# Rounding of the experts' weights on ScalarE in place of VectorE, with new rank tables

## The diff under test

ScalarE writes the eight rounded copies, each with a `Copy` activation; VectorE writes the eight differences as before. The rank tables of all engines are new. The diff, cut to the tables' rows of the first stage and the moved code:

```diff
     "act": {
-        "uth": ((0, 12, 37, 81),), "dtBC": ((1, 15, 43, 86),), "sp_abs": ((2, 17, 46, 91),),
-        "sp_pos": ((3, 19, 48, 89),), "sp_exp": ((4, 23, 49, 98),), "zn": ((5, 9, 40, 79),),
-        "sp_log": ((6, 27, 66, 102),), "zth": ((7, 20, 50, 97),),
-        "dA": ((8, 36, 78, 126), (10, 38, 80, 129), (11, 39, 83, 132), (13, 42, 85, 135), (14, 45, 90, 138), (16, 47,
...
+        "uth": ((0, 15, 47, 90),), "dtBC": ((1, 18, 50, 95),),
+        "experts_hi": ((2,), (3,), (4,), (5,), (21,), (28,), (30,), (44,)), "sp_abs": ((6, 23, 54, 100),),
+        "sp_pos": ((7, 25, 56, 99),), "zn": ((8, 12, 32, 84),), "sp_exp": ((9, 27, 55, 105),),
+        "zth": ((10, 29, 65, 107),), "sp_log": ((11, 36, 74, 111),),
+        "dA": ((13, 45, 83, 133), (14, 46, 86, 141), (16, 48, 88, 143), (17, 49, 92, 146), (19, 52, 94, 149), (20,
...
     "dve": {
-        "u": ((0, 27, 66, 127),), "experts_hi": ((1,), (3,), (4,), (5,), (6,), (9,), (16,), (17,)),
-        "experts_lo": ((2,), (7,), (10,), (12,), (13,), (14,), (23,), (28,)), "g_stats": ((8, 11, 19, 61),),
-        "delta": ((15, 47, 103, 155),), "gate": ((18, 37, 83, 151),),
...
+        "u": ((0, 14, 56, 119),), "experts_lo": ((1,), (4,), (5,), (7,), (36,), (61,), (62,), (65,)),
+        "g_stats": ((2, 3, 9, 49),), "gate": ((6, 28, 84, 143),), "delta": ((8, 37, 96, 164),),
...
-        "gated": ((62, 123, 197, 280),), "m_stats": ((65, 70, 126, 136, 204, 224, 283, 285),),
...
+        "gated": ((53, 114, 190, 274),), "m_stats": ((57, 60, 120, 135, 193, 212, 275, 279),),
...
@@ -630,6 +634,11 @@
+                for k in range(PIECES):
+                    if at("experts_hi", k) == 0:
+                        act.wait_ge(experts_in, 16)
+                        fn(expert_piece(ew_hi_r, k), expert_piece(ew_raw, k), ACT.Copy).then_inc(experts_hi, 1)
+
@@ -779,10 +784,6 @@
-                for k in range(PIECES):
-                    if at("experts_hi", k) == 0:
-                        dve.wait_ge(experts_in, 16)
-                        v.tensor_copy(expert_piece(ew_hi_r, k), expert_piece(ew_raw, k)).then_inc(experts_hi, 1)
                 for k in range(PIECES):
                     if at("experts_lo", k) == 0:
                         dve.wait_ge(experts_hi, k + 1)
```

More of the change, by code:

```diff
@@ L64 @@
         "x": ((0,),), "BC_rows": ((1, 6, 13, 17),),
-        "BC": ((2, 8, 14, 19), (4, 9, 15, 20), (5, 11, 16, 21), (7, 12, 18, 22)), "late": ((3,),),
-        "eb_rows": ((10,),), "store": ((23, 24, 25, 26, 27, 28, 29, 30),),
+        "BC": ((2, 8, 14, 19), (4, 9, 15, 20), (5, 11, 16, 21), (7, 12, 18, 23)), "late": ((3,),),
+        "eb_rows": ((10,),), "store": ((22, 24, 25, 26, 27, 28, 29, 30),),
     },
     "pool": {
-        "g_rstd": ((0, 1, 19, 27),), "du": ((2, 16, 45, 76),),
-        "dBu": ((3, 21, 50, 81), (4, 22, 51, 83), (5, 23, 52, 87), (6, 26, 56, 89), (7, 28, 59, 90), (8, 29, 60, 94),
[4 rows of a table removed]
@@ L75 @@
-        "esum": ((38, 57, 75, 92, 109, 122, 132, 140), (40, 58, 78, 95, 111, 124, 133, 141)),
-        "ynw": ((46, 64, 88, 105, 119, 129, 135, 144),), "yrms": ((47, 65, 91, 106, 118, 131, 137, 145),),
-        "a_rstd": ((54, 73, 98, 110, 125, 134, 139, 146),), "b_rstd": ((61, 85, 108, 117, 130, 138, 143, 147),),
+        "g_rstd": ((0, 1, 7, 28),), "du": ((2, 17, 45, 79),),
+        "dBu": ((3, 21, 47, 83), (4, 22, 49, 84), (5, 23, 51, 89), (6, 24, 53, 90), (8, 27, 57, 93), (9, 29, 60, 96),
[4 rows of a table added]
+        "esum": ((36, 55, 75, 91, 108, 121, 131, 139), (38, 59, 78, 94, 109, 123, 132, 141)),
@@ L78 @@
+        "ynw": ((50, 65, 87, 103, 118, 126, 140, 144),), "yrms": ((52, 66, 86, 105, 120, 128, 138, 145),),
+        "a_rstd": ((58, 76, 92, 110, 125, 134, 142, 146),), "b_rstd": ((61, 82, 102, 117, 130, 135, 143, 147),),
     },
     "act": {
-        "uth": ((0, 12, 37, 81),), "dtBC": ((1, 15, 43, 86),), "sp_abs": ((2, 17, 46, 91),),
-        "sp_pos": ((3, 19, 48, 89),), "sp_exp": ((4, 23, 49, 98),), "zn": ((5, 9, 40, 79),),
-        "sp_log": ((6, 27, 66, 102),), "zth": ((7, 20, 50, 97),),
[3 rows of a table removed]
-        "q": ((24, 58, 108, 145),), "aexp": ((30, 70, 120, 169),), "att": ((31, 73, 125, 182),),
@@ L87 @@
[L87 to L92, removed]
@@ L93 @@
-        "xn3T": ((101, 133, 164, 181, 201, 212, 222, 227),), "h1": ((103, 137, 167, 187, 205, 215, 224, 229),),
-        "alpha": ((112, 147, 171, 193, 209, 217, 225, 230),), "avxT": ((116, 154, 174, 196, 214, 219, 228, 231),),
+        "uth": ((0, 15, 47, 90),), "dtBC": ((1, 18, 50, 95),),
+        "experts_hi": ((2,), (3,), (4,), (5,), (21,), (28,), (30,), (44,)), "sp_abs": ((6, 23, 54, 100),),
+        "sp_pos": ((7, 25, 56, 99),), "zn": ((8, 12, 32, 84),), "sp_exp": ((9, 27, 55, 105),),
+        "zth": ((10, 29, 65, 107),), "sp_log": ((11, 36, 74, 111),),
[3 rows of a table added]
+            185)), "q": ((34, 70, 115, 145),), "aexp": ((38, 77, 125, 179),), "att": ((40, 79, 135, 191),),
@@ new lines @@
+        "attT": ((42, 81, 142, 193),), "xn1": ((51, 69, 98, 129, 152, 164, 194, 207),),
+        "xh": ((53, 72, 103, 131, 155, 171, 197, 211),), "gth": ((58, 82, 113, 136, 157, 178, 200, 214),),
+        "silu": ((60, 85, 119, 139, 160, 181, 201, 216), (62, 89, 120, 144, 161, 187, 202, 218), (64, 91, 124, 148,
+            165, 188, 203, 222), (67, 96, 127, 150, 166, 192, 205, 225)),
+        "combT": ((76, 102, 130, 154, 177, 196, 215, 226),), "yss": ((87, 108, 138, 159, 183, 198, 219, 228),),
@@ L95 @@
+        "xn2T": ((93, 117, 147, 169, 189, 208, 224, 231),), "xn3": ((104, 134, 167, 186, 206, 212, 229, 234),),
+        "xn3T": ((109, 137, 170, 190, 209, 217, 230, 235),), "h1": ((114, 140, 173, 195, 210, 220, 232, 237),),
+        "alpha": ((121, 153, 176, 199, 213, 223, 233, 238),), "avxT": ((126, 163, 184, 204, 221, 227, 236, 239),),
     },
     "dve": {
-        "u": ((0, 27, 66, 127),), "experts_hi": ((1,), (3,), (4,), (5,), (6,), (9,), (16,), (17,)),
-        "experts_lo": ((2,), (7,), (10,), (12,), (13,), (14,), (23,), (28,)), "g_stats": ((8, 11, 19, 61),),
@@ L99 @@
-        "delta": ((15, 47, 103, 155),), "gate": ((18, 37, 83, 151),),
-        "scan": ((20, 59, 121, 195), (22, 64, 125, 199), (24, 69, 131, 203), (29, 72, 133, 208), (31, 75, 142, 209),
[6 rows of a table removed]
-            120, 191, 277)), "split_small": ((43,),), "amax": ((44, 105, 177, 256),), "arec": ((51, 111, 184, 260),),
-        "gated": ((62, 123, 197, 280),), "m_stats": ((65, 70, 126, 136, 204, 224, 283, 285),),
-        "m_mv": ((67, 85, 129, 140, 207, 228, 284, 287),), "xl": ((73, 100, 143, 182, 217, 263, 290, 311),),
@@ L110 @@
-        "logit": ((76, 104, 148, 187, 221, 267, 291, 313),), "top": ((78, 106, 150, 189, 223, 268, 293, 315),),
-        "gap": ((80, 107, 153, 192, 226, 269, 294, 316),), "topf": ((82, 109, 159, 194, 229, 274, 298, 318),),
[3 rows of a table removed]
-        "a_stats": ((116, 160, 215, 247, 282, 306, 325, 341),), "a_mv": ((117, 163, 218, 249, 286, 309, 326, 342),),
-        "x3": ((135, 173, 227, 253, 292, 314, 335, 344),), "b_stats": ((137, 190, 233, 255, 295, 317, 336, 345),),
-        "b_mv": ((141, 196, 240, 265, 296, 323, 338, 346),), "lg2": ((158, 211, 257, 297, 321, 330, 347, 351),),
@@ L118 @@
-        "lmax": ((162, 222, 259, 299, 322, 332, 348, 352),), "avx": ((170, 232, 262, 303, 328, 333, 350, 353),),
-        "lrec": ((174, 230, 272, 302, 327, 337, 349, 355),), "xout": ((193, 250, 278, 308, 334, 343, 354, 356),),
+        "u": ((0, 14, 56, 119),), "experts_lo": ((1,), (4,), (5,), (7,), (36,), (61,), (62,), (65,)),
+        "g_stats": ((2, 3, 9, 49),), "gate": ((6, 28, 84, 143),), "delta": ((8, 37, 96, 164),),
+        "scan": ((10, 50, 109, 189), (11, 51, 113, 194), (15, 55, 115, 200), (17, 63, 124, 204), (19, 66, 128, 210),
[6 rows of a table added]
+            110, 187, 270)), "split_small": ((31,),), "amax": ((38, 92, 165, 231),), "arec": ((41, 100, 177, 264),),
@@ new lines @@
+        "gated": ((53, 114, 190, 274),), "m_stats": ((57, 60, 120, 135, 193, 212, 275, 279),),
+        "m_mv": ((58, 72, 122, 159, 202, 228, 278, 294),), "xl": ((64, 94, 137, 176, 214, 245, 281, 305),),
+        "logit": ((67, 97, 141, 183, 217, 248, 285, 308),), "top": ((69, 101, 146, 185, 219, 252, 286, 309),),
+        "gap": ((71, 104, 148, 186, 221, 254, 289, 310),), "topf": ((73, 106, 150, 188, 223, 258, 292, 312),),
[3 rows of a table added]
+        "a_stats": ((121, 152, 196, 234, 276, 296, 318, 333),), "a_mv": ((125, 163, 199, 236, 277, 299, 324, 334),),
@@ L120 @@
+        "x3": ((129, 171, 207, 243, 282, 303, 327, 336),), "b_stats": ((131, 174, 211, 250, 288, 304, 329, 337),),
+        "b_mv": ((133, 179, 222, 253, 290, 306, 330, 338),), "lg2": ((154, 201, 249, 284, 307, 319, 339, 342),),
+        "lmax": ((160, 208, 251, 287, 311, 320, 340, 344),), "avx": ((166, 213, 259, 298, 313, 326, 341, 345),),
+        "lrec": ((178, 229, 255, 291, 321, 328, 343, 347),), "xout": ((181, 239, 272, 302, 325, 335, 346, 348),),
     },
     "pe": {
```

(12 more changed lines are left out.)

## The computation

```python
x = x + ssm(ctx_1024, _layernorm(x), ...)      # 16 states, recurrence over 256 steps, gate silu(z)
x = x + ffn(_layernorm(x), ...)                # h = x @ expert_w[e] + expert_b[e]; top 2 of 8; proj; rms norm
x = x + xattn(_layernorm(x), ctx_1024, ...)    # softmax(q k^T) from ctx, then x @ attention^T
x = x + ffn2(_layernorm(x), ...)               # sum_k alpha_k * U_k (V_k x)
```

## Baseline

| | |
|---|---|
| median of three executions | 260.0 us |
| the profiled execution | 260.5 us, span 258.7 us |
| busy: TensorE, VectorE, ScalarE, GpSimd | 223.5, 203.4, 186.5, 168.7 us (86, 79, 72, 65%) |
| chain that ended last, shares of the span | ScalarE 11%, TensorE 11%, issue 10%, GpSimd 9%, VectorE 7% |
| rounded copy of one piece on VectorE, first one | 0.42 us |
| difference of one piece on VectorE | 0.67 to 0.69 us |
| a 128 x 512 copy or tanh on ScalarE, alone | 0.57 to 0.60 us |
| a table load on ScalarE | 1.28 us |

### One profiled run, no edit

One profiled execution on the slowest core, in us unless ns is written; L12 is line 12 of the kernel. 1 busy time (PEld: TensorE's weight loads), 2 busy tenths in 40 slices (PEclk: granted clock), 3 DMA queues, 4 the chain that ended last, 5 costly groups with the idle time before them and its releaser, 6 DMA issues. The chain is left out here.

```text
span 258.7 us, 4024 instructions
## 1 busy us (share of the span) xinstructions
PE 223.5 (86%) x1132; PEld 170.6 (66%) x1132; DVE 203.4 (79%) x396; ACT 186.5 (72%) x438; POOL 168.7 (65%) x236
## 2 busy tenths in 40 slices
PE   8682967649679898999999989999999999989884
PEld 5451744438457676858767876887877869777562
DVE  2188879999999999999999999999996354445422
ACT  2239367875689999999999799599569485674340
POOL 3016825578598898899789799888767554380400
PEclk9955577777988999999999999999999999999999
DMA  7939819472049000049720000000000000000001
GB/s 258 403 124 367 340 38 291 168 206 121 0 111 345 39 1 3 1 104 340 312 64 0 21 3 1 0 4 20 1 0 23 0 0 24 0 3 20 23 0 41
DMA packets 7526, 24.70 MB, mean 95 GB/s; under 512 B 1224, under 2 KB 2896, under 8 KB 7120
## 3 DMA queue, kind: packets, MB, share of 16 engines
q1 hardware_dynamic: 7504, 24.44, 26.9%
HBM read 23.24 MB, written 1.18 MB: 94 GB/s over the span
## 5 line engine op out<-in xcount | busy, mean ns | idle before, releaser
L460 POOL TENSOR_TENSOR dBu<-du,Brep 128x512 f32<-128x512 f32 x64 | 82.4, 1296 | 19.1 <-DVE dA L806 18.9
L806 DVE TENSOR_TENSOR_SCAN dA<-dA,dBu 128x512 f32<-128x512 f32 x64 | 77.2, 1217 | 0.7 <-POOL dBu L460 0.2
L615 ACT ACTIVATE dA<-delta,negA_n 128x256 f32<-128x256 f32 x128 | 55.0, 466 | 10.6 <-DVE hC L819 10.2
L997 PE MATMUL yT<-early_sb,hC 128*128 128x128 f32 x256 | 40.7, 292 | 6.7 <-DVE hC L819 6.4
L819 DVE TENSOR_TENSOR hC<-dA,Crep 128x512 f32<-128x512 f32 x64 | 42.8, 678 | 3.2 <-PE yT L997 2.6
L997 PEld LDWEIGHTS yT<-early_sb,hC 128*128 128x128 f32 x256 | 31.0, 149 | 16.1 <-DVE hC L819 11.8
L629 ACT ACTIVATE ew_raw<-ew_raw,whalf 128x256 f32<-128x256 f32 x64 | 35.0, 594 | 4.5 <-POOL whalf L496 3.5
L746 DVE TENSOR_TENSOR ew_raw<-hE,ew_raw 128x512 f32<-128x512 f32 x32 | 21.6, 679 | 11.0 <-ACT ew_raw L629 10.9
L916 PE MATMUL hE<-ew_hi,xh 128*128 128x512 f32 x64 | 28.8, 450 | 1.0 <-DVE ew_raw L746 0.7
L916 PE MATMUL hE<-ew_lo,xh 128*128 128x512 f32 x64 | 25.5, 398 | 0.0
L916 PE MATMUL hE<-ew_hi,xl 128*128 128x512 f32 x64 | 25.4, 398 | 0.0
(11 more groups left out here) (179 smaller groups left out, 471.5 us busy)
## 6 DMA issues: line engine op xcount, KB each, us to landing
Brep<-BC_rows SPq DMA_DIRECT2D x16, 512.0 KB, 7.1
Crep<-BC_rows SPq DMA_DIRECT2D x16, 512.0 KB, 8.0
ew_raw<-experts SPq DMA_DIRECT2D x1, 2048.0 KB, 9.7
late_sb<-late SPq DMA_DIRECT2D x1, 1950.0 KB, 9.9
xin<-x SPq DMA_DIRECT2D x1, 1024.0 KB, 11.7
out<-xout SPq DMA_DIRECT2D x8, 128.0 KB, 1.9
early_sb<-early SPq DMA_DIRECT2D x1, 763.0 KB, 4.5
ctx<-ctxT SPq DMA_DIRECT2D x1, 512.0 KB, 6.0
```

Source lines behind the costliest of these rows:

```text
L460: nc.gpsimd.tensor_tensor(dBu[:, n % 2], du[:, b % 2], rows(Brep, b, n).unsqueeze(1).to_broadcast([P, H, L]), ALU.mult).then_inc(dBu_done. ...
L615: i = fn(halves(dA[n % 2][:, :])[:, h], delta[:, b % 2, h], ACT.Exp, scale=negA_n[:, h * DS + n:h * DS + n + 1])
L806: v.tensor_tensor_scan(out=dA[n % 2][:, :], data0=dA[n % 2][:, :], data1=dBu[:, n % 2].rearrange("p h l -> p (h l)"), initial=0.0, op0=ALU ...
L997: i = nc.tensor.matmul(halves(yT[:, :])[:, k, h * P:(h + 1) * P], hC[:, n % 2, h, k * P:(k + 1) * P], ident, is_transpose=True, start=Fals ...
```

## Measured

New time over old: 1.0055, so slower.

| | before | after |
|---|---|---|
| median of 20 executions | 260.01 us | 260.73 us |
| profiled execution, its span | 260.5, 258.7 us | 261.17, 259.4 us |
| busy VectorE, ScalarE | 203.4, 186.5 us | 200.6, 190.7 us |
| ratio after / before | | 1.0055, 95% interval 1.0033 to 1.0077 |

The change made the kernel 0.55% slower. The ratio compares executions in the fast state alone, which leaves out three of the kernel before (261.4 to 261.8 us, over 1.5% above its fastest), and so it lies above the quotient of the medians, 1.0028. VectorE has 2.8 us less to do, ScalarE 4.2 us more.

A forecast was written before the change was run, and what follows sets the result against it. VectorE was taken to bound the kernel from sequence 0's scans to sequence 3's. 2 us earlier against 2.4 us of late differences made 0.4 us worse; with a little from the other reordering, 259.5 us, range 255.5 to 263.

The forecast's parts named there:

- The copies leave time on VectorE that was mostly idle: Ahead of sequence 0's scans VectorE waits for other engines; eight copies of about 0.4 us leaving it free mostly idle time.
- Four copies fit in ScalarE's wait ahead of `sp_abs`: On ScalarE, four copies of about 0.55 us fit in the 2.22 us it waits for sp_abs.
- `gate` earlier, `xc` and `uth` of sequence 1 with it, `delta` and the first scan later: First stage: gate 22.0 instead of 24.84 us, xc's end 29.2 for 32.05; delta 23.9 for 22.49, first scan 27.8 for 26.40.
- Sequence 0 ends 2 us earlier by this exchange: zth and gate ahead of sp_log and delta: 2.8 us gained, partly eaten by 1.4 us; net 2 us at sequence 0's end.
- Four differences in the full stretch cost 2.4 us: Behind the first scan, where VectorE is full, four differences (before, two, in waits) cost about 0.6 us each, 2.4 us.
- The other reordering: The rest of the new order, place not named, may give a little against a sum 0.4 us worse, giving 259.5 us.
- The other side, 257.0 us: Earlier xc brings all 2.8 us, first scans' delay hides in waits, three late differences fall into waits; over 1% faster: 0.30.

## Review

### Why the prediction was wrong

**The main cause.** The copies cost the kernel before nothing where they stood, so moving them could give next to nothing: with all eight left out and made by nobody it took 260.22 us for 260.12, ratio 0.9994 (0.9948 to 1.0041). They lay ahead of the first scan, in time in which VectorE then waits for other engines: in the kernel after it is busy 4.74 us less up to the first scan and idle 6.1 us more. What does cost is the new places of the differences: four instead of two of them come behind the first scan. Postponing the last four to these places in the old kernel, with nothing else changed, gave 1.0145 (1.0094 to 1.0196); the move alone in the old order, copies on ScalarE, gave 1.0099 (1.0051 to 1.0147). These places are the table's choice, since in the kernel after the late differences start 13 to 26 us behind the end of their copies. A table that keeps all differences ahead of the first scan was not run.

The timed ratios lead from the kernel before to the kernel after in three steps. The move alone: 1.0099, some 2.6 us slower. The new order with it, but `gate` of sequence 0 still behind `delta`: 1.0130 (1.0077 to 1.0184), 0.8 us slower again, though the two intervals overlap. `gate` ahead of `delta`: 1.0055, some 2 us faster. That adds up to the 1.4 us of the measured 0.55%. The forecast had 2.4 us slower, 0.9 us faster and 2 us faster for the same three.

Point by point, against the forecast of 259.5 us, slightly faster than 260.0:

- *The copies leave time on VectorE that was mostly idle:* right, and stronger than it was put, by the kernel without copies.
- *Four copies fit in ScalarE's wait ahead of `sp_abs`:* right. They run from 15.34 us to 17.5, and `sp_abs` starts at 17.66 us for 17.39.
- *`gate` earlier, `xc` and `uth` of sequence 1 with it, `delta` and the first scan later:* right, almost to the number. `gate` came at 22.19 us (forecast 22.0), `xc` ended at 29.68 (29.2), `delta` came at 24.20 (23.9), the first scan at 27.77 (27.8).
- *Sequence 0 ends 2 us earlier by this exchange:* its own terms, 2.8 less 1.4, give 1.4 us, and nothing was named for the other 0.6. Undoing the exchange cost about 2 us by the timed ratios, with wide intervals. In the traces of the two kernels the operation that closes the scan of sequence 0 (`gated`) comes 1.33 us earlier, and this was no lead: VectorE's work left at 65 us is 154.2 us after and 154.3 before, because three differences had moved behind that point.
- *Four differences in the full stretch cost 2.4 us:* right in direction and near in size for the move alone (2.6 us). Postponing the differences without moving the copies cost 1.45%, some 3.8 us, and in its trace more than half of the loss is not the differences' own time: operations of VectorE that GpSimd holds up, and TensorE's wait and lower clock behind them. Nor does the size hold in the new order: without the four late differences the new kernel took 1.0073 (1.0032 to 1.0115), no less than with them, though the intervals leave room for some 1.2 us. So how much of the 0.55% is the differences' own time is left open.
- *"The other reordering may give a little", which took the sum from 0.4 us slower to 0.5 us faster:* this is the step that failed. No row stood behind it. The timed ratios show no gain where 0.9 us was credited, but 1.0130 for 1.0099, 0.8 us the other way and not clear of the noise. Nor do the traces of the two kernels show one: from `xl` of unit 1 (an early step of the second half of sequence 0) to the end the new order takes 163.87 us for 163.54, with another first stage ahead of it still 163.93, and the old order with the new first stage 163.69. Only beside the move alone in the old order, whose trace takes 166.23 us there, is the new order 2.4 us shorter in that stretch; that execution lay above its kernel's median (264.44 for 263.09 us), and the timed ratio of the whole has no such gain. Without the credit the sum was 0.4 us slower, on the side that was measured (0.7 us by the medians, 1.4 us by the ratio); that it would have been so near is in part luck, since its terms do not simply add.
- *The other side, 257.0 us:* it asked that the whole 2.8 us of the earlier `xc` come through and the late differences cost nothing. Of the first, undoing the exchange shows about 2 us; the second may hold in the new order, where leaving them out gained nothing that was measured; but the old kernel had lost nothing to the copies, so there was no gain from the move itself to add.

### What to carry to other kernels

Before work is moved off an engine that looks full, look whether it is full where that work stands: the time is only won if what follows it does not wait for someone else, and a kernel that leaves the work out prices the whole idea in one run. If the moved work has a successor on the old engine, price the successor's new place as well, since here that cost more than the work itself. Credit for a reordered schedule needs a row; where none bears on it, it belongs in the range and not in the forecast.

### What the runs showed of the hardware

In these traces VectorE and GpSimd hold each other up. In the kernel before, the last rounded copy waited for GpSimd's `du`, and this timeline shows it: two copies that take 0.4 us each are recorded with 1.82 us, up to 24.92, just past the end of `du` at 24.64; `gate` could start only then.

```profile
23.10 1.82 DVE L785 CAST ew_hi<-ew_raw 128x512 fp32r<-128x512 f32 x2
23.27 1.37 POOL L445 TENSOR_TENSOR du<-delta,u 128x512 f32<-128x512 f32 x1 [1.01 <-DVE delta L774]
```

In the kernel after, `u` of sequence 3, an operation of 0.69 us, took 1.79 us while GpSimd summed experts' outputs:

```profile
109.14 1.79 DVE L774 SCALAR_TENSOR_TENSOR u<-uth,uhalf 128x512 f32<-128x512 f32 x1
```

```profile
108.91 1.47 POOL L507 TENSOR_TENSOR ew_raw<-ew_raw 128x512 f32<-128x512 f32 x1 [0.36 <-DVE ew_raw L751]
```

It goes the other way too: in the old kernel with its last differences postponed a `dBu` that started at 52.08 us, while a difference ran, took 1.55 us instead of 1.27. The operations that were held up have all their inputs in SBUF; the scans and the products with C, which read PSUM, overlap with GpSimd without it (the 64 scans of the kernel before take 1.18 to 1.23 us, whether GpSimd is busy at their start or not). The Trainium skill, "SBUF — State Buffer", section "Who interferes with whom", states that a VectorE instruction with two SBUF inputs contends with a GpSimd instruction that reads SBUF, that a VectorE copy in a two-port mode contends with GpSimd too, and that whoever issues first blocks the other for the whole instruction; the trace agrees, with 1.0 to 1.1 us for each operation of VectorE held up that is shown here and 0.28 us for the `dBu`. Which operations collide depends on small shifts of time. With the order of the kernel before behind them, three kernels reached `xl` of unit 1 at 93.58, 93.97 and 94.18 us and took 166.23, 163.69 and 166.03 us from there to the last `xout`: the first and the third had `x2` held up by 1.0 us, the second did not.
